# A slot table for each engine in the mixing and scan stage of an RWKV layer with routed experts

## The chip, the cores and the metric

One core of a Trainium2 chip runs the whole kernel. The metric is the device time in microseconds (us), as the median of several runs.

## The reference, cut to what matters

Input x is 2 sequences of 4096 tokens with 256 channels. The first layer mixes each token with the one before it, makes r, k, v and a decay w from four mixes, and runs a recurrence per head (16 heads of 16 channels). Then come a norm, an output product, a residual and a second norm. The second layer sends each token to 2 of 32 experts.

```python
xx = shift(x) - x
m = jnp.tanh((x + xx * maa_x) @ maa_w1)            # four parts of 32: w, k, v, r
xw = x + xx * (maa_w + mw);  xk = ...;  xv = ...;  xr = ...
r, k, v = xr @ W_r, xk @ W_k, xv @ W_v
w = exp(-exp(decay + tanh(xw @ decay_w1) @ decay_w2))
# per head, over time:
kv = outer(k_t, v_t);  y_t = r_t . (S + u * kv);  S = w_t * S + kv
x1 = layernorm(x + (layernorm(y) * g + b) @ W_o)
# router: softmax(x1 @ gate_w + gate_b), top 2 of 32 experts with 615 slots each
out = layernorm(x1 + weighted sum of gelu(x1 @ w1[e] + b1[e]) @ w2[e] + b2[e])
```

## The kernel before, in words

The kernel has three stages: mixing and scan with routing (`time_mix`, the first 1260 us or so), the experts, and a last norm. The change touches only the first. There the 8192 tokens are cut into 16 chunks of 512, channels on the partitions in two halves h. For a chunk, the recurrence is 32 scans of 128x512 on VectorE (DVE), two to a *pair*: 16 pairs p, four scans to a *quad* q.

For each pair TensorE (PE) spreads v over the state's rows (`spread_v`, into one of two banks `vb[:, p % 2]`), DVE multiplies that by k (L887) and scans (L894). For each quad GpSimd (POOL) multiplies the states by r (`multiply`, L1287) and PE sums that into `ypsum` (`reduce_y`, L629); after four quads PE adds the u term with `ident` (L635), and ScalarE (ACT) copies the half away (`keep_y`).

Around the scans of chunk i, two other jobs run in 32 *slots* s, two per pair: `stage_a` of chunk i+1 (all that comes before its scans) and `stage_c` of chunk i-1 (all that comes after). Each engine's instruction stream is written out by hand by the same loop: at slot s an engine issues those steps whose entry in a table is s. One table `AT` serves all engines for stage_a, with DVE and POOL one slot later for some steps or three (`LATER`), and one table `C_AT` serves all for stage_c. The engines work in order and meet only in semaphores.

Steps of stage_a: `x0, x1` (turns of x), `hid` (product, tanh, split into `hid_parts`), `mw0..mr1` (four mixes times two halves: PE product, then DVE or ACT, then POOL), `dw`, `K0..V1, R0, R1` (products), `e0, e1` (decay), `B0, B1` (the u term, `uT` on DVE), and `keep` (a flag that clears the carry at a sequence's start). All their products go through the two banks `pa`, by turns in the order of the table (`FA`), so a step's product waits until the step two before it has been taken out of the bank (`a_fill`).

Steps of stage_c: `turn` (y to tokens), `stat1, root1, norm1`, `back`, `wo` (output product), `z` (residual, DVE), `stat2, root2, norm2`, `x1T`, `gate`, `top` (choice of experts, DVE), `ratio` (ACT), `count` (PE), `place` (DVE), `scatter` (POOL with eight indirect DMAs). They share the one bank `pc`.

In `body` each engine's order within a pair is written out: DVE does slot 2p of stage_a, the pair's products and scans, slot 2p of stage_c, slot 2p+1 of stage_a, slot 2p+1 of stage_c. PE does the spread for the *next* pair, slot 2p of stage_a, a reduce (where one is due), slot 2p of stage_c, and slot 2p+1 of both. The spread for pair p+1 needs the scans of pair p-1.

```python
def spread_v(i, par, p):
    wait_from(pe, scanned, stage_value(i, NU, 2 * p - 2))
def a_fill(i, name):
    wait_from(pe, drained_sem(name), stage_value(i, NAB, FA[name] // 2))
```

SyncE's queue carries x, the residual rows, `v_stack` and the stored x1.

Of the kernel before, what the change touches and what calls it, by code (L numbers as in the profile page):

```python
# [101 lines left out]
def time_mix(nc, x_rows, sums, xe_dram, maa_x, maa_w, maa_k, maa_v, maa_r, maa_w1, maa_w2, decay,  # L102
# [29 lines left out]
    with ExitStack() as ctx:  # L132
# [179 lines left out]
        def per_chan(v):  # L312
# [153 lines left out]
        def _(pe):  # L466
# [87 lines left out]

            def c_fill(i, k):
                wait_from(pe, c_drained, stage_value(i, NCF, k))

            def stage_c(i, par, s):
                for k in range(2):
                    if s == C_AT["turn"] + k:  # L560
# [7 lines left out]
                    if s == C_AT["back"] + k:  # L568
# [7 lines left out]
                    if s == C_AT[f"wo{k}"]:  # L576
# [7 lines left out]
                    if s == C_AT["x1T"] + k:  # L584
# [7 lines left out]
                if s == C_AT["gate"]:  # L592
# [6 lines left out]
                if s == C_AT["count"]:  # L599
# [36 lines left out]

            def body(i, par, do_a, do_c):
                for p in range(NPAIR):

                    if p + 1 < NPAIR:  # L640
                        spread_v(i, par, p + 1)
                    elif do_a:
                        spread_v(i + 1, 1 - par, 0)
# [72 lines left out]
        def _(dve):  # L716
# [51 lines left out]
            def stage_a(i, par, s):  # L768
                if isinstance(i, int) and i == 0 and s == AT["mw0"] + 1:
                    late_constants()  # L770
                if s == 0 and not (isinstance(i, int) and i == 0):
# [3 lines left out]
                if s == AT["x1"] + 1:  # L775
# [5 lines left out]
                for f, n in enumerate(DVE_MIXES):  # L781
                    for h in range(NH):
                        if s == AT[f"m{n}{h}"] + 1:
# [7 lines left out]
                if s == AT["hid"] + LATER["hid"]:  # L791
# [3 lines left out]
                for h in range(NH):  # L795
                    if s == AT[f"V{h}"] + LATER["V"]:
# [4 lines left out]
                for h in range(NH):  # L801
                    if s == AT[f"B{h}"] + LATER["B"]:
# [13 lines left out]
            def stage_c(i, par, s):  # L816
                if s == C_AT["norm1"]:
                    invert(i, 0)
                for k in range(2):
                    if s == C_AT[f"z{k}"]:  # L820
# [8 lines left out]
                if s == C_AT["stat2"]:  # L829
# [7 lines left out]
                if s == C_AT["norm2"]:  # L837
                    invert(i, 1)
                if s == C_AT["top"]:
# [4 lines left out]
                if s == C_AT["top"]:  # L844
# [18 lines left out]
                if s == C_AT["place"]:  # L863
# [11 lines left out]

            def body(i, par, do_a, do_c):
                for p in range(NPAIR):
                    half = p // (NPAIR // NH)
                    q = p // 2
                    if do_a:  # L880
                        stage_a(i + 1, 1 - par, 2 * p)
# [16 lines left out]
                    if do_a:  # L898
                        stage_a(i + 1, 1 - par, 2 * p + 1)
# [97 lines left out]
        def _(act):  # L997
# [23 lines left out]
            def stage_a(i, par, s):  # L1021
                if isinstance(i, int) and i == 0 and s in FILL_SLOTS:
                    fill(FILL_SLOTS.index(s))
                if isinstance(i, int) and i == 0 and s == SLOTS - 1:
                    act.wait_ge(wo_kept, 3 * NH)
                    set_start(0, 0, 0)
                if s == 0:
# [7 lines left out]
                for h in range(NH):  # L1035
                    if s == AT[f"x{h}"]:
                        drain(i, f"x{h}")
                        act.activation(xT[:, h, 1:TC + 1], pa_of(f"x{h}"), ACT.Copy).then_inc(drained_sem(f"x{h}"), 1)
                if isinstance(i, int) and i == 0 and s == AT["mv0"]:
                    act.wait_ge(s_w, 16 * len(loads))  # L1040
                    act.wait_ge(s_const, N_CONST)
                if s == AT["hid"]:
# [5 lines left out]
                for f, n in enumerate(MIXES):  # L1048
                    for h in range(NH):
                        if s == AT[f"m{n}{h}"] and n not in DVE_MIXES:  # L1050
# [5 lines left out]
                if s == AT["dw"]:  # L1056
                    drain(i, "dw")
                    act.activation(hid_w[:], pa_of("dw")[0:DDEC, :], ACT.Tanh).then_inc(drained_sem("dw"), 1)
                for h in range(NH):
                    if s == AT[f"K{h}"]:  # L1060
# [4 lines left out]
                    if s == AT[f"V{h}"]:  # L1065
# [5 lines left out]
                    if s == AT[f"e{h}"]:  # L1071
# [7 lines left out]
                    if s == AT[f"R{h}"]:  # L1079
# [4 lines left out]
            def stage_c(i, par, s):  # L1084
                for k in range(2):
                    if s == C_AT["turn"] + k:
# [8 lines left out]
                    if s == C_AT["back"] + k:  # L1095
# [5 lines left out]
                    if s == C_AT["x1T"] + k:  # L1101
# [3 lines left out]
                if s == C_AT["stat1"]:  # L1105
# [7 lines left out]
                if s == C_AT["root1"]:  # L1113
# [3 lines left out]
                if s == C_AT["root2"]:  # L1117
# [3 lines left out]
                for which, (name, rows, ready) in enumerate((("norm1", y_tok, LN1_AT), ("norm2", x1, X1_AT))):  # L1121
                    if s == C_AT[name]:
# [9 lines left out]
                if s == C_AT["ratio"]:  # L1132
# [27 lines left out]

            def body(i, par, do_a, do_c):
                for p in range(NPAIR):
# [4 lines left out]
                    if p == LAG - 1 and do_c:  # L1167
# [704 lines left out]
```

## Time and profile before

| | us |
|---|---|
| median of 3 runs (2281.99 to 2285.14) | 2284.76 |
| the profiled execution, its own time | 2281.4 |
| the profiled execution, its span | 2279.7 |
| first scan of chunk 0 to last scan of chunk 15 | 50.0 to 1229.8 |

The mean granted clock of TensorE in the span is 0.935 of full speed. The span runs from the first to the last instruction in the trace; the execution's own time has 1.7 us around it. "Busy" leaves out waiting. Idle time of an engine that sets no end costs nothing. A wait is named with the instruction that ended it.

### The profile page before, as it was taken

The page shows a single profiled execution, that of the slowest core. Times are in us where ns is not written, and L with a number is a line of the kernel's source. Part 1 is how long each engine was busy: PE and PEld are TensorE (multiplying, and loading weights), DVE is VectorE, ACT ScalarE, POOL GpSimd, SP SyncE. Part 2 cuts the span into 40 slices and gives each one's busy share as a digit, 9 for nine tenths or more (in the row PEclk, how much of TensorE's full clock was granted, in tenths as well). Part 3 has the DMA queues.
Part 4 walks back from the last instruction along what each step waited for, and adds up shares of the span by engine and source line. Part 5 has one row for each costly group of instructions (what it writes and reads, how often), then busy time and mean ns, then how long its engine had stood idle before and what let it go on. Part 6 is the DMA issues. An engine that isn't in the chain of part 4 may idle for free. (4 is left out here: it accounts for less than half of the span.)

```text
span 2279.7 us, 30795 instructions
## 1 busy us (share of the span) xinstructions
PE 1916.2 (84%) x9894; PEld 1331.5 (58%) x9894; DVE 1819.9 (80%) x3070; ACT 1089.3 (48%) x2115; POOL 1374.2 (60%) x942
## 2 busy tenths in 40 slices
PE   7787788778887888788865499999999999999980
PEld 3333343334343343334323499999999999999980
DVE  4999999999999999999996466666666666666655
ACT  2244455435543554445432355555555555555546
POOL 4777788777877787778874144444444444454430
PEclk9999999999998999999977699999999999999995
DMA  9821211121112111111120255555555554455437
GB/s 237 213 52 47 65 38 47 47 65 47 47 37 62 49 42 48 49 53 35 41 71 30 84 124 124 123 123 123 121 121 120 118 120 119 119 119 118 120 60 295
DMA packets 160602, 209.28 MB, mean 92 GB/s; under 512 B 12828, under 2 KB 136128, under 8 KB 160512
## 3 DMA queue, kind: packets, MB, share of 16 engines
q1 hardware_dynamic: 106176, 143.07, 21.6%
q0 software_dynamic: 28672, 34.78, 8.9%
q10 hardware_dynamic: 25664, 30.35, 4.9%
q8 instruction: 41, 0.67, 0.1%
q14 instruction: 49, 0.40, 0.1%
HBM read 118.65 MB, written 75.53 MB: 85 GB/s over the span
## 5 line engine op out<-in xcount | busy, mean ns | idle before, releaser
L894 DVE TENSOR_TENSOR_SCAN S<-wT,S,vb 128x512 f32<-128x512 f32 x512 | 624.7, 1261 | 0.0
L1287 POOL TENSOR_TENSOR prod<-S,rT 128x2048 f32<-128x2048 f32 x128 | 536.8, 4200 | 137.5 <-DVE S L894 136.8
L1541 PE MATMUL up<-x_parts,w_parts 128*128 128x308 f32 x3072 | 464.7, 308 | 1.9 <-DVE x_parts L1656 1.9
L1556 PE MATMUL down<-w_parts,h_parts 128*128 128x512 f32 (+1 forms) x1280 | 452.2, 396 | 0.0
L1541 PEld LDWEIGHTS up<-x_parts,w_parts 128*128 128x128 f32 x3072 | 439.8, 189 | 4.6 <-issue 2.2
L1618 POOL TENSOR_TENSOR ye<-ye,weight 128x256 f32<-128x256 f32 (+1 forms) x155 | 191.7, 1237 | 371.3 <-DVE ye L1715 371.3
L1594 ACT ACTIVATE h_full<-up,b_now 128x616 f32<-128x616 f32 x256 | 198.5, 776 | 432.0 <-PE up L1541 366.3
L1626 POOL DMA_INDIRECT sums<-ye,sum_at x160 | 281.6, 1760 | 159.9 <-POOL ye L1618 132.6
L1701 DVE TENSOR_TENSOR h_parts<-h_full,h_parts 128x616 fp32r<-128x616 f32 x256 | 206.6, 807 | 195.2 <-ACT h_parts L1594 195.0
L1559 PE MATMUL down<-w_parts,h_parts 128*128 128x256 f32 (+1 forms) x1280 | 357.3, 279 | 0.0
L887 DVE TENSOR_TENSOR vb<-vb,kT 128x512 f32<-128x512 f32 x512 | 327.6, 685 | 25.0 <-PE vb L619 24.7
L619 PE MATMUL vb<-v_stack,pick_v 128*128 128x512 f32 x512 | 211.3, 497 | 111.9 <-DVE S L894 111.9
L1556 PEld LDWEIGHTS down<-w_parts,h_parts 128*128 128x128 f32 (+1 forms) x1280 | 235.1, 184 | 65.0 <-DVE h_parts L1701 7.8
L1559 PEld LDWEIGHTS down<-w_parts,h_parts 128*128 128x128 f32 (+1 forms) x1280 | 235.4, 184 | 0.0
L629 PE MATMUL ypsum<-prod,sum_y 128*32 128x512 f32 x1024 | 159.0, 697 | 63.8 <-POOL prod L1287 34.4
L619 PEld LDWEIGHTS vb<-v_stack,pick_v 128*128 128x128 f32 x512 | 92.2, 206 | 202.6 <-DVE S L894 147.4
L1594 ACT ACTIVATE h_parts<-up,b_now 128x616 fp32r<-128x616 f32 x256 | 196.3, 767 | 0.0
L525 PE MATMUL pa<-hid_parts,maa_w_sb 128*128 128x512 f32 x384 | 141.1, 475 | 23.4 <-DVE hid_parts L793 13.0
L1273 POOL TENSOR_TENSOR xm<-xm,xT 128x512 f32<-128x512 f32 x128 | 137.9, 1086 | 21.6 <-DVE xm L788 16.6
L1320 POOL DMA_INDIRECT expert_in_rows<-x_row,put_slot x120 | 118.3, 986 | 48.5 <-issue 35.5
L1711 DVE TENSOR_TENSOR ye<-down,b_sb 128x256 f32<-128x256 f32 (+1 forms) x160 | 68.0, 425 | 90.7 <-PE down L1559 89.5
L525 PEld LDWEIGHTS pa<-hid_parts,maa_w_sb 128*128 128x128 f32 x384 | 74.9, 211 | 82.7 <-issue 27.3
(232 smaller groups left out, 2673.1 us busy)
## 6 DMA issues: line engine op xcount, KB each, us to landing
w_raw<-in_L_ffn_w_dram SPq DMA_DIRECT2D x32, 1024.0 KB, 7.4
xm<-in_L_ffn_w_dram SPq DMA_DIRECT2D x32, 1024.0 KB, 11.0
expert_in_rows<-y_tok ACTq DMA_DIRECT2D x30, 652.5 KB, 9.2
v_stack<-v_parts SPq DMA_DIRECT2D x64, 256.0 KB, 4.5
xe<-expert_in_rows SPq DMA_DIRECT2D x31, 522.0 KB
x_tok<-in_L_attn_x_dram SPq DMA_DIRECT2D x16, 512.0 KB, 3.8
x_res<-in_L_attn_x_dram SPq DMA_DIRECT2D x16, 512.0 KB, 3.8
rows<-sums SPq DMA_DIRECT2D x16, 512.0 KB, 6.0
```

What stands on the lines that cost most here:

```text
L525: last = pe.matmul(pa_of(f"m{n}{h}"), w2_sb[:, wp, f, h * P:(h + 1) * P], hid_parts[:, hp, :], start=k == 0, stop=k == 2)
L619: pe.matmul(vb[:, p % 2, g, :], pick_v[:, j % JG, :], v_stack[:, par, half, j // JG, :], start=True, stop=True).then_inc(vb_full, 1)
L887: dve.tensor_tensor(vb[:, p % 2, g, :], vb[:, p % 2, g, :], kT[:, par, half, :], ALU.mult).then_inc(kv_done, 1)
L894: dve.tensor_tensor_scan(line[:, 1:TC + 1], wT[:, par, half, :], vb[:, p % 2, g, :], line[:, 0:1], ALU.mult, ALU.add).then_inc(scanned, 1)
L1287: pool.tensor_tensor(prod[:, q % 2], S[:, q % RING, :, 0:TC], rT[:, par, half, None, :].to_broadcast([P, QUAD, TC]), ALU.mult).then_inc(pr ...
L1541: last = pe.matmul(up[:, f % 2, half, 0:HC], w1_parts[:, par, wp, k, f * P:(f + 1) * P], x_parts[:, par, xp, k, half * HC:(half + 1) * HC] ...
L1556: pe.matmul(down[0:m, (par * TILES + t) % 2, :, :], h_parts[:, 0, f, t * P:t * P + m], w2_parts[:, par, :, f, :], start=f == 0, stop=False)
L1559: last = pe.matmul(down[0:m, (par * TILES + t) % 2, 0, :], h_parts[:, 1, f, t * P:t * P + m], w2_parts[:, par, 0, f, :], start=False, stop ...
L1594: act.activation(out.rearrange("p (a b) -> p a b", a=2), up[:, f % 2, :, 0:HC], ACT.Gelu, bias=b1_now[:, par, f:f + 1]).then_inc(gelu_done, 1)
L1618: pool.tensor_tensor(ye[0:m, par, t, :], ye[0:m, par, t, :], weight[0:m, par, t:t + 1].to_broadcast([m, C]), ALU.mult).then_inc(y_weighed, 1)
L1626: pool.indirect_dma_start(out=sums[:, :], out_offset=bass.IndirectOffsetOnAxis(ap=sum_at[0:m, par, t:t + 1], axis=0), in_=ye[0:m, par, t, ...
L1701: dve.tensor_tensor(h_parts[:, 1, f, :], h_full[:, f % 2, :], h_parts[:, 0, f, :].bitcast(F32), ALU.subtract).then_inc(h_low, 1)
```

## The change

Each engine gets a table of its own for stage_a (`AT` for PE, `ACT_AT`, `DVE_AT`, `POOL_AT`) and for stage_c (`C_PE`, `C_ACT`, `C_DVE`, `C_POOL`). `keep_y` stands at other pairs. PE's reduce stands behind slot 2p+1 of stage_a instead of ahead of slot 2p of stage_c. A step of stage_a may have a negative slot, which is a slot of the body before (only `keep` has one); `run_a` serves that.

```diff
-        AT = {"x0": 0, "x1": 1, "hid": 2, "mw0": 5, "mw1": 6, "mk0": 7, "mk1": 8, "mv0": 9, "mv1": 10, "dw": 11,
-              "K0": 12, "K1": 13, "V0": 15, "V1": 16, "mr0": 18, "mr1": 19, "e0": 20, "e1": 21, "R0": 23, "R1": 24,
-              "B0": 27, "B1": 28}
+        AT = {"x0": 0, "x1": 0, "hid": 1, "mw0": 5, "mw1": 5, "mk0": 7, "mk1": 8, "mv0": 9, "mv1": 10, "dw": 11,
+              "K0": 12, "K1": 12, "V0": 15, "V1": 16, "mr0": 17, "mr1": 19, "e0": 21, "e1": 22, "R0": 23, "R1": 24,
+              "B0": 27, "B1": 29}
+        ACT_AT = {"x0": 1, "x1": 1, "hid": 2, "mv0": 7, "mv1": 10, "dw": 11, "K0": 12, "K1": 12, "V0": 15, "V1": 16,
+                  "mr0": 18, "mr1": 19, "e0": 19, "e1": 21, "R0": 26, "R1": 26}
+        DVE_AT = {"keep": -1, "xx": 1, "hid": 4, "mw0": 6, "mw1": 7, "mk0": 7, "mk1": 9, "V0": 18, "V1": 19, "B0": 31,
+                  "B1": 31}
+        POOL_AT = {"mw0": 6, "mw1": 7, "mk0": 8, "mk1": 9, "mv0": 10, "mv1": 11, "mr0": 17, "mr1": 20, "R0": 24,
+                   "R1": 25}
+        EARLY = 3
-        LATER = {"hid": 3, "V": 3, "B": 3}
-        C_AT = {"turn": 6, "stat1": 8, "root1": 10, "norm1": 12, "back": 14, "wo0": 17, "z0": 18, "wo1": 19,
-                "z1": 20, "stat2": 21, "root2": 22, "norm2": 23, "x1T": 25, "gate": 27, "top": 28, "ratio": 28,
-                "count": 30, "place": 30, "scatter": 31}
+        C_PE = {"turn0": 5, "turn1": 7, "back0": 15, "back1": 18, "wo0": 19, "wo1": 20, "x1T0": 26, "x1T1": 26,
+                "gate": 28, "count": 29}
+        C_ACT = {"turn0": 4, "turn1": 7, "stat1": 8, "root1": 8, "norm1": 13, "back0": 16, "back1": 16, "root2": 20,
+                 "norm2": 25, "x1T0": 26, "x1T1": 26, "ratio": 27}
+        C_DVE = {"inv1": 13, "z0": 20, "z1": 22, "stat2": 22, "inv2": 24, "top": 30, "place": 31}
+        C_POOL = {"scatter": 31}
+        KEEP_Y = 2
+        KEEP_Y0 = 11
...
         def chunks(eng, body, stage_a, tail):
-            for s in range(SLOTS):
+            for s in range(-EARLY, SLOTS):
                 stage_a(0, 0, s)
+                if s >= 0:
+                    stage_a(1, 1, s - SLOTS)
...
+            def run_a(i, s):
+                stage_a(i + 1, (i + 1) % 2, s)
+                if i + 2 < NCHUNK:
+                    stage_a(i + 2, i % 2, s - SLOTS)
...
+                    def reduce():
+                        if p in (LAG - 4, LAG - 2) and do_c:
+                            reduce_y(i - 1, 1 - par, NQ + (p - LAG) // 2)
+                        if p >= LAG and (p - LAG) % 2 == 0:
+                            reduce_y(i, par, (p - LAG) // 2)
+
+                    spread()
                     if do_a:
-                        stage_a(i + 1, 1 - par, 2 * p)
-
-                    if p in (LAG - 4, LAG - 2) and do_c:
-                        reduce_y(i - 1, 1 - par, NQ + (p - LAG) // 2)
-                    if p >= LAG and p % 2 == 0:
-                        reduce_y(i, par, (p - LAG) // 2)
+                        run_a(i, 2 * p)
                     if do_c:
                         stage_c(i - 1, 1 - par, 2 * p)
                     if do_a:
-                        stage_a(i + 1, 1 - par, 2 * p + 1)
+                        run_a(i, 2 * p + 1)
+                    reduce()
                     if do_c:
                         stage_c(i - 1, 1 - par, 2 * p + 1)
...
-                    if p == LAG - 1 and do_c:
+                    if p == KEEP_Y and do_c:
                         keep_y(i - 1, 1)
-                    if p == LAG + 2 * QH:
+                    if p == KEEP_Y0:
                         keep_y(i, 0)
```

Every other edit puts an engine's own table in the place of the shared one. In ACT's stage_a the fills of chunk 0 (DMAs that clear the experts' rows) now stand behind the drains of x0 and x1 within a slot.

## Rows read from the trace of the kernel before

**Rows 1.** The page, busy time of each engine.
```profile
PE 1916.2 (84%) x9894; PEld 1331.5 (58%) x9894; DVE 1819.9 (80%) x3070; ACT 1089.3 (48%) x2115; POOL 1374.2 (60%) x942
```
**Rows 2.** Busy by stretch: us, PE, PEld, DVE, ACT, POOL, PEclk, DMA, GB/s.
```profile
565.70:639.40 73.70, 58.62 (x246) 28.64 (x246) 69.95 (x109) 35.54 (x89) 59.24 (x39) 0.96 0.17 50
```
**Rows 3.** Waits of DVE, 50 to 1230 us: total, times, longest.
```profile
DVE vb L887 <- PE vb L619: 24.7, 27, 2.2
DVE rstd L814 <- ACT rstd L1119: 10.6, 14, 0.8
DVE xm L788 <- issue: 9.7, 15, 0.7
DVE v_parts L799 <- ACT v_full L1070: 4.8, 13, 0.4
```
**Rows 4.** Timeline of DVE: start, us, instruction, idle before it and who ended it.
```profile
184.88 2.44 DVE L894 TENSOR_TENSOR_SCAN S<-wT,S,vb 128x512 f32<-128x512 f32 x2
...
551.52 1.30 DVE L887 TENSOR_TENSOR vb<-vb,kT 128x512 f32<-128x512 f32 x2 [1.71 <-PE vb L619]
...
577.02 0.75 DVE L788 SCALAR_TENSOR_TENSOR xm<-pa,mu,xx 128x512 f32<-128x512 f32 x1 [0.65 <-issue]
...
598.52 1.30 DVE L887 TENSOR_TENSOR vb<-vb,kT 128x512 f32<-128x512 f32 x2 [1.00 <-PE vb L619]
...
629.76 0.29 DVE L841 TENSOR_TENSOR logits<-pc,gate_bias 128x128 f32<-128x128 f32 x1
...
632.39 0.29 DVE L862 TENSOR_TENSOR hits<-onehot 128x128 bf16<-128x128 f32 x1
...
634.40 2.44 DVE L894 TENSOR_TENSOR_SCAN S<-wT,S,vb 128x512 f32<-128x512 f32 x2
...
1159.90 2.44 DVE L894 TENSOR_TENSOR_SCAN S<-wT,S,vb 128x512 f32<-128x512 f32 x2
```
**Rows 5.** Timeline of PE in two chunks.
```profile
541.98 3.52 PE L541 MATMUL pa<-xm,wr_sb 128*128 128x512 f32 x4 [1.78 <-POOL xm L1273]
...
562.43 1.22 PE L619 MATMUL vb<-v_stack,pick_v 128*128 128x512 f32 x2 [3.61 <-DVE S L894]
...
568.20 1.88 PE L510 MATMUL pa<-xT,maa_w_sb 128*128 128x512 f32 x4
...
593.39 1.96 PE L541 MATMUL pa<-xm,wk_sb 128*128 128x512 f32 x4 [1.26 <-POOL xm L1273]
...
597.69 1.03 PE L619 MATMUL vb<-v_stack,pick_v 128*128 128x512 f32 x2
```
**Rows 6.** Timeline of POOL, 560 to 600 us.
```profile
562.45 4.19 POOL L1287 TENSOR_TENSOR prod<-S,rT 128x2048 f32<-128x2048 f32 x1 [6.74 <-DVE S L894]
...
580.66 4.22 POOL L1287 TENSOR_TENSOR prod<-S,rT 128x2048 f32<-128x2048 f32 x1
...
591.11 2.13 POOL L1273 TENSOR_TENSOR xm<-xm,xT 128x512 f32<-128x512 f32 x2
```
**Rows 7.** Timeline of ACT, 616 to 622 us.
```profile
616.95 1.28 ACT L1119 ACT_TABLE_LOAD   x1
...
620.50 0.84 ACT L1126 ACTIVATE offset<-minus_mean,rstd 128x1 f32<-128x1 f32 x4
...
621.37 2.08 ACT L1130 ACTIVATE x_row<-x_row,offset,rstd 128x256 f32<-128x256 f32 x4
```
**Rows 8.** Timeline of PE, the steps x1T1 and B0.
```profile
626.41 0.66 PE L589 MATMUL pc<-ident,x_row 128*128 128x128 f32 x4 [0.22 <-ACT yT L1103]
626.90 1.02 PE L552 MATMUL pa<-xx,sum_own 128*128 128x512 f32 x2
```
**Rows 9.** Timeline of DVE, after the last scans of chunk 15.
```profile
1239.50 0.76 DVE L906 BATCH_NORM_STATS2 stats<-pa 128x6 f32<-128x256 f32 x2 [8.63 <-PE pa L665]
```
**Rows 10.** PE by 4 us stretch: us, PE busy, PEclk, DMA, GB/s.
```profile
560.00:564.00 4.00, 1.57 (x5) 0.78 0.00 0
```

More of the change, by code:

```diff
@@ L559, in stage_c @@
                 for k in range(2):
-                    if s == C_AT["turn"] + k:
+                    if s == C_PE[f"turn{k}"]:
                         c_fill(i, k)
@@ L567, in stage_c @@
                         last.then_inc(c_full, 1)
-                    if s == C_AT["back"] + k:
+                    if s == C_PE[f"back{k}"]:
                         c_fill(i, 2 + k)
@@ L583, in stage_c @@
                         last.then_inc(c_full, 1)
-                    if s == C_AT["x1T"] + k:
+                    if s == C_PE[f"x1T{k}"]:
                         c_fill(i, 6 + k)
@@ L598, in stage_c @@
                     last.then_inc(c_full, 1)
-                if s == C_AT["count"]:
+                if s == C_PE["count"]:
                     c_fill(i, 9)
@@ L768, in stage_a @@
             def stage_a(i, par, s):
-                if isinstance(i, int) and i == 0 and s == AT["mw0"] + 1:
-                    late_constants()
-                if s == 0 and not (isinstance(i, int) and i == 0):
+                if s == DVE_AT["keep"] and i > 0:
                     dve.tensor_scalar(keep_now[:, par:par + 1], keep[:, bass.ds(i, 1)], 1.0, None, ALU.mult
                                       ).then_inc(keep_set, 1)
-                if s == AT["x1"] + 1:
+                if isinstance(i, int) and i == 0 and s == DVE_AT["mw0"]:
+                    late_constants()
+                if s == DVE_AT["xx"]:
                     wait_drained(dve, i, "x0")
@@ L790, in stage_a @@
                                                      ).then_inc(drained_sem(f"m{n}{h}"), 1)
-                if s == AT["hid"] + LATER["hid"]:
+                if s == DVE_AT["hid"]:
                     dve.wait_ge(hid_split, stage_value(i, 1, 1))
@@ L836, in stage_c @@
                         dve.bn_aggr(mv[:, t, :], stats[:, t, :]).then_inc(s_dve, 1)
-                if s == C_AT["norm2"]:
+                if s == C_DVE["inv2"]:
                     invert(i, 1)
-                if s == C_AT["top"]:
+                if s == C_DVE["top"]:
                     dve.wait_ge(c_full, stage_value(i, NCF, 9))
@@ L843, in stage_c @@
                                       ).then_inc(c_drained, 1)
-                if s == C_AT["top"]:
+                if s == C_DVE["top"]:
                     dve.wait_ge(c_drained, stage_value(i, NCF, 9))
@@ L1021, in stage_a @@
             def stage_a(i, par, s):
[L1022 to L1027, printed above, removed]
+                if s == ACT_AT["x0"]:
                     wait_from(act, mixed, stage_value(i, MIX * NH, 0))
@@ L1035, in stage_a @@
                 for h in range(NH):
-                    if s == AT[f"x{h}"]:
+                    if s == ACT_AT[f"x{h}"]:
                         drain(i, f"x{h}")
                         act.activation(xT[:, h, 1:TC + 1], pa_of(f"x{h}"), ACT.Copy).then_inc(drained_sem(f"x{h}"), 1)
-                if isinstance(i, int) and i == 0 and s == AT["mv0"]:
+                if isinstance(i, int) and i == 0 and s in FILL_SLOTS:
+                    fill(FILL_SLOTS.index(s))
+                if isinstance(i, int) and i == 0 and s == SLOTS - 1:
+                    act.wait_ge(wo_kept, 3 * NH)
+                    set_start(0, 0, 0)
+                if isinstance(i, int) and i == 0 and s == ACT_AT["mv0"]:
                     act.wait_ge(s_w, 16 * len(loads))
                     act.wait_ge(s_const, N_CONST)
-                if s == AT["hid"]:
+                if s == ACT_AT["hid"]:
                     drain(i, "hid")
@@ L1049, in stage_a @@
                     for h in range(NH):
-                        if s == AT[f"m{n}{h}"] and n not in DVE_MIXES:
+                        if n not in DVE_MIXES and s == ACT_AT[f"m{n}{h}"]:
                             drain(i, f"m{n}{h}")
@@ L1085, in stage_c @@
                 for k in range(2):
-                    if s == C_AT["turn"] + k:
+                    if s == C_ACT[f"turn{k}"]:
                         act.wait_ge(c_full, stage_value(i, NCF, 1 + k))
@@ L1094, in stage_c @@
                         ins.then_inc(c_drained, 1)
-                    if s == C_AT["back"] + k:
+                    if s == C_ACT[f"back{k}"]:
                         act.wait_ge(c_full, stage_value(i, NCF, 3 + k))
@@ L1100, in stage_c @@
                         ins.then_inc(c_drained, 1)
-                    if s == C_AT["x1T"] + k:
+                    if s == C_ACT[f"x1T{k}"]:
                         act.wait_ge(c_full, stage_value(i, NCF, 7 + k))
@@ L1116, in stage_c @@
                                    ).then_inc(root_done, 1)
-                if s == C_AT["root2"]:
+                if s == C_ACT["root2"]:
                     act.wait_ge(s_dve, stage_value(i, NCH, LN1_AT + 2 * TPC))
@@ L1291, in stage_c @@
             def stage_c(i, par, s):
-                if s == C_AT["scatter"]:
+                if s == C_POOL["scatter"]:
                     pool.wait_ge(fresh_set, stage_value(i, 1, 1))
```

75 lines of the change are left out of this document (44 added, 31 removed).

## The prediction, made before the changed kernel had run

> **What bounds the kernel now.** I read the page first. VectorE (DVE) is busy 80% of the span and TensorE 84% [rows 1], but those are averages over two stages. The slices show the first 1230 us with DVE at nine tenths or more, and the experts after them with TensorE there. The change touches only the first stage. In the stretches by chunk, DVE is busy 69.95 of 73.7 us, TensorE 58.6, GpSimd (POOL) 59.2 and ScalarE (ACT) 35.5 [rows 2]. So DVE sets this stage, and what can be gained is its idle time. The waits of DVE from 50 to 1230 us give that in one view [rows 3]: 24.7 + 10.6 + 9.7 + 4.8 and four smaller lines of 3.2 together, in all 53.0 us.
>
> The DVE timeline tells where they sit. Call T the end of the scans of pair 15. From the scans at 184.88 to those at 1159.90 are 13 chunks, 75.0 us each [rows 4]. In the chunk from 562.4 to 636.8 (74.5 us) DVE stands 0.65 before the first xm (it has just made hid_parts, and TensorE must still do the third pass) and 1.00 before pair 8; by the view of the waits it also stands 0.37 a time before v_parts and 0.76 before the second reciprocal, and a little before pair 12. In 5 of the 13 chunks that last wait is between 1.6 and 1.9 instead (1.71 at 551.52), and the TensorE timeline says why: at 541.98 four passes for R took 3.52 us at the lower clock, against 1.96 for the four passes at 593.39 [rows 4, 5].
>
> The wait of 1.00 before pair 8 has another root. POOL works without a pause from T: the product of quad 7 (4.19), the scatter with its eight indirect DMAs, the product of quad 0 at 580.66, and the adds of mixes k at 591.11, which end at T+30.9 [rows 6]. TensorE stands 1.26 for them, then does K0, a reduce, K1, and only then the spread for pair 8, at 597.69 [rows 5]. So the stretch from T to pair 8 is set by POOL, and a DVE that merely arrives there earlier gains nothing.
>
> **The change part by part.** Nothing is computed more or less. Each engine runs the same work at other slots, so I cost it by the order on each engine, with durations from these rows and, for pieces under 1.2 us, from their neighbours in the same timelines. One pair of DVE takes 3.54 us (two products, 1.30 together, and two scans, 2.44, which overlap a little).
>
> *The routing step (top, 629.76 to 632.68, 2.92 us) and B0 (0.6)* move from before pair 15's scans to after them. This moves 3.5 us of DVE work from before T to after it. The amount is the same, but POOL's chain starts at T, so DVE now reaches pair 8 later against it. After T come top 2.9, B0 and B1 1.2, keep 0.1, place 1.0: pair 0 starts at T+5.2. Then 8 pairs (28.3), xx 1.1, hid_parts 0.6, four xm 2.6, a reciprocal 0.1: pair 8 at T+37.9. POOL must wait for place until T+5.2 instead of starting the scatter at T+4.2, so its adds end at T+31.9 and the spread comes at T+37.1 at the latest. The 1.00 is gone, because DVE is no longer early; without this move the 0.65 below would only lengthen that wait.
>
> *hid_parts from after pair 2's scans to before pair 2* puts 3.5 us of scans between it and the first xm: the 0.65 (9.7 in all) is gone, if hid is there. x0, x1 and hid now follow one another on TensorE, but count (slot 29) makes TensorE stand until the hits are made, T+2.9. Then two spreads to T+5.0, x0 and x1 to T+6.7, ACT's copies to T+7.3, hid (twice 1.88, overlapping, 3.6) to T+11.0, tanh and copy to T+12.3. DVE asks at T+13.4: 1.1 us of cover.
>
> *keep one slot earlier, and ACT's x slots:* ACT no longer waits for keep, which was off DVE's path. *POOL's table* leaves the order of its instructions as it was (r's first mix at slot 17 instead of 19 still lies between the products of quads 3 and 4): zero, and the trace would show another order if I misread it. *The fills* stay in the same slots of the first chunk's lead-in, where the order of mixing work on each engine doesn't change either: zero.
>
> *wo, z, stat2, root2 and the second reciprocal:* a whole pair of scans now lies between stat2 and that reciprocal, so its 0.76 (10.6 in all) goes. V0 and V1 sit at slots 18 and 19 as before, but TensorE forms V0 right behind the spread and ACT takes it ahead of the back turn, at about T+40.7 with DVE asking at T+41.5: the 4.8 goes.
>
> *reduce behind slot 2p+1, e1 to slot 22:* pair 10 on TensorE is wo1, e0, reduce and ident, without e1 (1.1). The spread for pair 12 is there at about T+55.9, DVE asks at T+56.5. Margins of 0.4 to 0.9 remain for pairs 11 to 14.
>
> *root2 between e0 and e1 on ACT* puts a table load in front of e1; the number of loads per chunk stays four, as the first tanh after it needs none. The load took 1.28 us [rows 7]. With all of it behind e1's arrival at T+57.0, e1's bank is free at T+59.0, and TensorE, after the spread for pair 13, asks for it at T+59.7: zero; without that cover it would cost its 1.28 per chunk, 18 us.
>
> *The new wait.* ACT's R0 and R1 moved to slot 26, behind norm2 (offsets 0.84, rows 2.08 [rows 7]), which waits for the reciprocal at T+60.1. ACT is through with R1 at T+65.0, the x1T turns with ACT's two copies run to T+66.4 (each turn 0.66) and B0 takes 1.02 [rows 8], all in pair 13, ahead of the spread for pair 15. That spread starts at T+67.4 and serves DVE 0.5 later; DVE asks at T+67.2. Wait 0.7 per chunk, 14 chunks: 9.8 us. Bounds: 0 (the queue is 0.7 faster) and 1.9 per chunk, the largest wait for a spread in a steady chunk now.
>
> *Clock.* TensorE's margins are now below 1 us at several pairs, and a four-pass group at the lower level takes 1.56 longer [rows 5]. Today such stretches cost 5 waits of about 1.6 in 13 chunks, 0.6 per chunk. I take 0.8 per chunk for them and for small lateness, 11 us; bounds 0 and 2.9.
>
> *The last chunk:* its top now lies after the last scans, where DVE idles 8.63 us anyway [rows 9] and POOL is busy with quad 7's product for 4.2: 2.9 us gained. Place is ready about when that product ends, so the tail behind it keeps its length.
>
> The sum: 2281.4 (the profiled execution's own time; its span is 2279.7) - 53.0 - 2.9 + 9.8 + 11 = 2246.3. The profiled execution lies 3.4 below the median of the runs, so the forecast is 2249.
>
> **The rivals.** *A, hid comes late (slower).* TensorE stands about 2.6 us after T, right before x and hid. It stands 3.61 there today [rows 5], and the granted clock was 0.78 in the 4 us stretch around it [rows 10]. If the whole of hid runs at the lower level it takes 3.5 longer, x and the spreads 1.5, and DVE waits 5.0 - 1.1 = 3.9 before pair 2: 55 us over 14 chunks, 2304. Against it: hid itself ran at the upper level after today's longer standstill (four passes in 1.88 [rows 5]). It decides above 2.2 us of mean lateness. The Trainium skill (TensorE: Matmul & The Clock Gate, Part 1) says the throttled clock is the default and activity releases it; the dips after today's standstill agree. *B, given back in small change (about the same).* The spreads for pairs 11 to 14 are each 0.7 late: 2.1 per chunk, 29 us, 2278. For it: in-order TensorE and margins of 0.4 to 0.9; against it: nearly every long wait of TensorE in these pairs ends before the asking pair. *C, the pair 15 wait does not arise*, since the queue needs less than I added up: 9.8 less and a little of the clock's share, 2236.
>
> **How the numbers follow.** Forecast 0.60 (its own range 2240 to 2262), C 0.14, B 0.15, A 0.11. B straddles the line: 0.2% of the time, 4.6 us, is about what a measurement of this kernel tells from no change. Faster: 0.60 + 0.14 + 0.09 = 0.83; within: 0.06; slower: 0.11. The low end takes both unknown costs at nothing, 2281.4 - 55.9 + 3.4 = 2229; the high end, 2279, takes in B and leaves A out.
>
> **What would show it.** DVE's period falls from 75.0 to about 72.5. Its waits before xm, reciprocal and v_parts vanish; top stands after pair 15's scans; TensorE's count waits for the hits; one wait for a spread remains, before pair 15. Wrong: a DVE wait before hid_parts (A), spread waits before pairs 11 to 14 (B), or a wait before pair 8 still there.

## The result and the profile after

The change makes the kernel faster, by less than half of what was forecast. The kernel after takes 2266.82 us (median of 4 runs, 2265.22 to 2267.39), the kernel before 2283.95 (4 runs, 2281.99 to 2285.14). The ratio is 0.9925 with a 95% interval of 0.9914 to 0.9937: 17.1 us gained, 35 forecast. The time lies inside the range given, at 2229 to 2279, but the forecast's own narrower range (2240 to 2262) missed it. The profiled execution has a span of 2265.2 us, 14.5 below that of the kernel before; the ledger below is made of these two.

The first line of the page of the kernel after answers to [rows 1]:

```profile
PE 1897.8 (84%) x9894; PEld 1336.0 (59%) x9894; DVE 1846.9 (82%) x3070; ACT 1079.0 (48%) x2115; POOL 1363.5 (60%) x942
```

The number of instructions of every engine is as before. But VectorE is busy 27.0 us longer (1819.9 in [rows 1]). The same 3070 instructions, and more time: some of them take longer, and the gain is what is left over. Next come the waits of DVE from 50 to 1230 us, in the columns of [rows 3]:

```profile
DVE hid_parts L815 <- ACT hid_parts L1075: 13.6, 9, 1.8
DVE stats L933 <- PE pa L688: 4.8, 1, 4.8
DVE vb L914 <- PE vb L633: 1.1, 3, 0.4
DVE scratch L889 <- PE pc L622: 0.7, 1, 0.7
```

All four lines of [rows 3] are gone or nearly so (vb 24.7 to 1.1, rstd, xm and v_parts to nothing). One is new, hid_parts with 13.6; stats lies behind the last scans and was 8.63 there [rows 9]. A reader who stops here expects a gain of nearly 40 us. What ate it is in no view of waits. The view of the groups by line, first of the kernel before, then of the kernel after, shows it (columns: count, busy us, mean ns of one, idle before):

```profile
L853 DVE TENSOR_TENSOR gap<-top 128x4 f32<-128x4 f32 x15 | 2.2, 147 | 0.0
```
```profile
L875 DVE TENSOR_TENSOR gap<-top 128x4 f32<-128x4 f32 x15 | 40.9, 2728 | 0.0
```

gap is the difference of the two best logits of each row, four numbers a partition, in the middle of the routing step. It went from 0.147 to 2.728 us, 38.7 us in all. The timelines of DVE and of POOL in the kernel after, around the end of pair 15's scans, tell what it does in that time:

```profile
546.82 2.44 DVE L921 TENSOR_TENSOR_SCAN S<-wT,S,vb 128x512 f32<-128x512 f32 x2
...
550.76 0.18 DVE L874 FIND_INDEX8 top_i<-top,logits 128x8 uint32<-128x32 f32 x1
550.87 2.65 DVE L875 TENSOR_TENSOR gap<-top 128x4 f32<-128x4 f32 x1
...
1212.93 3.88 DVE L875 TENSOR_TENSOR gap<-top 128x4 f32<-128x4 f32 x1
```
```profile
549.34 4.15 POOL L1320 TENSOR_TENSOR prod<-S,rT 128x2048 f32<-128x2048 f32 x1 [0.39 <-DVE S L921]
...
1212.64 4.15 POOL L1320 TENSOR_TENSOR prod<-S,rT 128x2048 f32<-128x2048 f32 x1 [4.13 <-PE ypsum L643]
```

POOL's product of quad 7 begins at 549.34 and ends at 553.49; gap ends at 553.52. In the last chunk the product ends at 1216.79 and gap at 1216.81. So gap, whatever its size, ends when the product ends: in all 15 chunks its end lies 0.01 to 0.03 us behind that of the product. In the kernel before, the routing step stood ahead of pair 15's scans; there the product of quad 6 was over at 630.18 and gap came at about 631.5.

The hid step is late in 9 of the chunks. One of them, in the timelines of PE and then of DVE of the kernel after:

```profile
554.67 0.18 PE L619 MATMUL pc<-seen,ones 128*128 128x32 bf16 x1 [5.75 <-issue]
...
555.05 2.05 PE L633 MATMUL vb<-v_stack,pick_v 128*128 128x512 f32 x4
556.90 1.91 PE L512 MATMUL pa<-ident,x_tok 128*128 128x128 f32 x8
559.54 3.70 PE L523 MATMUL pa<-xT,maa_w_sb 128*128 128x512 f32 x4 [0.73 <-ACT xT L1060]
563.08 1.88 PE L525 MATMUL pa<-xT,w_before 128*128 128x512 f32 x4
```
```profile
566.24 0.69 DVE L815 TENSOR_TENSOR hid_parts<-pa,hid_parts 128x512 fp32r<-128x512 f32 x1 [1.18 <-ACT hid_parts L1075]
```

TensorE stands 5.75 us for the hits, which stand behind gap, and then runs the spreads, x and the first half of hid at the lower clock (granted clock 0.50 of full speed from 554.6 to 563.1; 3.70 us for four passes). The second half runs at full speed (1.88) in this chunk, and took 2.25 in the next.

Busy by stretch of the two kernels, from DVE's first scan to the end of the last scans of pair 15 (T of chunk 15), and behind it; first before, then after (columns as in [rows 2]):

```profile
49.99:1229.88 1179.89, 934.82 (x3768) 444.26 (x3768) 1115.16 (x1694) 535.45 (x1346) 916.57 (x561) 0.92 0.21 58
...
1229.88:2279.70 1049.82, 945.85 (x6034) 870.67 (x6034) 683.98 (x1333) 538.32 (x743) 431.65 (x343) 0.95 0.49 123
```
```profile
50.32:1211.33 1161.01, 915.32 (x3742) 449.00 (x3746) 1137.97 (x1676) 524.13 (x1342) 905.53 (x561) 0.93 0.21 59
...
1211.33:2265.20 1053.87, 946.58 (x6064) 870.14 (x6056) 688.42 (x1350) 539.34 (x747) 431.93 (x343) 0.95 0.48 123
```

Length less DVE's busy time is its idle time: 64.7 us before, 23.0 after. With that the ledger closes:

| term | forecast, us | in the two profiles, us |
|---|---|---|
| DVE's idle time in the stretch | -53.0 + 9.8 + 11 = -32.2 | -41.7 |
| the last chunk's top leaves the stretch | -2.9 | -2.9 |
| gap in the 14 other chunks (37.0 less 2.1) | 0 | +34.9 |
| rest of DVE's busy time in the stretch | 0 | -9.1 |
| ahead of the first scan | 0 | +0.3 |
| behind the last scans | 0 | +4.1 |
| sum | -35.1 | -14.4 |

The -9.1 is what remains of the busy time, spread over many lines (uT from 20.4 to 19.2 us is the largest). Part of it is that an instruction that follows another without a stop starts about 0.1 us before that one ends; it was not separated further. The average period, from T to T of the steady chunks, fell from 75.0 to 74.3 us.

### The profile page after: what moved, and what is told of

Read it like the earlier page. It is cut to its first block and busy times, and to the rows that moved or that the text cites. A ratio compares the mean times of both kernels' runs of the same rounds, so it can differ in the third digit from the quotient of the medians.

```text
span 2265.2 us, 30809 instructions
## 1 busy us (share of the span) xinstructions
PE 1897.8 (84%) x9894; PEld 1336.0 (59%) x9894; DVE 1846.9 (82%) x3070; ACT 1079.0 (48%) x2115; POOL 1363.5 (60%) x942
## 5 line engine op out<-in xcount | busy, mean ns | idle before, releaser
L643 PE MATMUL ypsum<-prod,sum_y 128*32 128x512 f32 x1024 | 143.2, 633 | 1.0 <-ACT y_sum L1187 0.7
L538 PE MATMUL pa<-hid_parts,maa_w_sb 128*128 128x512 f32 x384 | 114.2, 420 | 30.5 <-DVE v_parts L821 28.3
L1304 POOL TENSOR_TENSOR xm<-xm,xx 128x512 f32<-128x512 f32 x64 | 81.6, 1275 | 58.4 <-ACT xm L1082 58.4
```

The lines of the kernel that those rows point to most:

```text
L643: last = pe.matmul(ypsum[32 * g:32 * g + 32, :], sum_y[:, jj, :], prod[:, q % 2, g, :], start=jj == 0, stop=False)
```

## The experiments

Each kernel ran on the same chip as runs of the kernel before, and its ratio is to those. e1 to e4 ran together, then e5, e6, e7 and e9, then e10, e12 and e14. All of them compute the whole of it.

**e1: the routing step behind the scans, alone.** The kernel before with

```
-  "gate": 27, "top": 28, "ratio": 28, "count": 30, "place": 30, "scatter": 31}
+  "gate": 27, "top": 30, "ratio": 30, "count": 30, "place": 31, "scatter": 31}
```

> The kernel before, with the routing step alone moved behind the scans of pair 15 (top, ratio and count at slot 30, place at 31). Theory of the shared path: the subtraction gap, which reads two tensors of SBUF, cannot run beside POOL's product of quad 7, so it takes about 2.65 us here instead of 0.15; place comes later, the 1.00 before pair 8 goes, and the chunk is 74.0 to 76.0 us where it was 75.0. The prediction's theory (the move costs nothing): gap stays at 0.15 and the chunk falls by the 1.0 of pair 8 to about 74.0, some 15 us in all with the last chunk's top.

Measured: 2295.61 us, ratio 1.0046 (1.0029 to 1.0062). One part of the change alone makes the kernel slower by 10.8 us, and gap has 2647 ns in it (groups by line of e1 from 50 to 1230 us, which leaves out the last chunk's gap, then its waits):

```profile
L853 DVE TENSOR_TENSOR gap<-top 128x4 f32<-128x4 f32 x14 | 37.1, 2647 | 0.0
```
```profile
DVE rstd L814 <- ACT rstd L1119: 10.5, 14, 0.8
DVE vb L887 <- PE vb L619: 7.3, 4, 4.1
```

The waits for a spread fell from 24.7 to 7.3, the way the forecast said of this part; gap took 35.0 us more in these 14 chunks (37.1, less 14 times 0.147). The chunk took 75.9 us on average, in the expected range.

**e2: POOL's product held back.** The kernel after; POOL waits for the hits before the product of quad 7:

```
+  if p == NPAIR - 1 and do_c:
+      pool.wait_ge(s_dve, stage_value(i - 1, NCH, HITS_AT))
```

> The changed kernel; POOL starts quad 7's product only when the hits are made, so that no POOL instruction runs beside the routing step. Theory of the shared path: gap falls from 2.65 to 0.15, the hits come 2.5 us sooner, and with them x and hid, so most of the 13.6 us before hid_parts goes too; but POOL's chain starts 2.9 us after T, its adds of mixes k end near T+35 and a wait of about 2 us before pair 8 comes back. Chunk about 73 us instead of 74.2, kernel 2245 to 2255. Rival (gap is slow for a reason of its own): gap stays at 2.65, POOL is 5 us later, and the kernel is slower than the changed one, above 2285.

Measured: 2236.32 us, ratio 0.9784 (0.9767 to 0.98), 30 us under the kernel after by one added wait. DVE and POOL of e2:

```profile
545.65 0.14 DVE L875 TENSOR_TENSOR gap<-top 128x4 f32<-128x4 f32 x1
```
```profile
546.94 4.23 POOL L1320 TENSOR_TENSOR prod<-S,rT 128x2048 f32<-128x2048 f32 x1 [3.19 <-DVE hits L884]
```

gap is back at 0.14. The product starts 3.19 us late, which costs part of the gain: the waits for spreads are 15.1 us, for hid 8.4. The time lies 9 us below the expected 2245 to 2255: the wait before pair 8, expected at 2 us a chunk, was 0.3 to 0.4 in 7 chunks and 1.1 to 4.1 in only five.

**e3: the routing step with one SBUF source.** The kernel after; the logits are written back to the PSUM bank and read there by max, the index search and the compares, and ScalarE makes gap:

```
-  dve.tensor_tensor(gap[:], top[:, :, 1], top[:, :, 0], ALU.subtract)
-  dve.tensor_tensor(onehot[:, c], expert_id..., row_experts[:, :, c:c + 1]..., ALU.is_equal)
+  dve.tensor_tensor(onehot[:, c], raw, top[:, :, c:c + 1]..., ALU.is_equal)
+  dve.tensor_tensor(hits[:], raw, top[:, :, 1:2]..., ALU.is_ge)
...
+  act.activation(gap[:, t:t + 1], top[:, t, 0:1], ACT.Identity, bias=top[:, t, 1:2], scale=-1.0)
```

> The changed kernel; the routing step reads at most one tensor of SBUF in each DVE instruction: the logits are written back into their PSUM bank, maxima and indices are taken from there, the two one-hot rows are compared from the logits with the two maxima, hits from one comparison with the second, and gap is made by ACT in four small activations. Theory of the shared path: no instruction of the routing step waits for POOL, the step takes about 3 us instead of 5.3, POOL's product still starts at T, hid arrives before DVE asks, and the chunk is 70.8 to 72, the kernel 2220 to 2238. Rival (any DVE instruction on SBUF at this place waits for POOL, or the lock only moves to the next): one of the one-hot rows or the cast takes over 2 us and the kernel stays within 8 us of the changed one.

Measured: 2252.06 us, ratio 0.9858 (0.9841 to 0.9874). Better, but the block had only moved one instruction on, to the cast of the expert numbers (eight a partition, one source), 173 ns in the kernel after. DVE of e3:

```profile
545.66 2.48 DVE L878 CAST x_row<-top_i 128x8 f32<-128x8 uint32 x1
```
```profile
L878 DVE CAST x_row<-top_i 128x8 f32<-128x8 uint32 x15 | 35.0, 2334 | 0.5
```

The product began at 543.96 and took 4.15; the cast ends 0.03 behind it. So "two sources in SBUF" was too narrow a reading, and the number for e3, 2220 to 2238, fell with it. The rival named the cast, but it allowed 8 us of gain at most, and 15 were measured: of these, 8.5 are VectorE's (gap and cast took 43.5 us together in the kernel after, the cast 35.0 here) and 4.2 a shorter wait for hid (9.4 after 13.6).

**e4: the product in four pieces.** The kernel after; the product of quad 7 is issued as four instructions of 128x512.

```
+  if q == NQ - 1:
+      for g in range(QUAD):
+          last = pool.tensor_tensor(prod[:, q % 2, g, :], S[:, q % RING, g, 0:TC], rT[:, par, half, :], ALU.mult)
```

> The changed kernel; POOL's product of quad 7 is made by four instructions of 128x512 in place of one of 128x2048. Theory of the shared path, held for a whole instruction: gap waits at most for one piece, 1.1 us, but each further DVE instruction with two tensors of SBUF (two one-hot rows, hits) may wait for a piece again: the step is between 0 and 1.5 us shorter than with one product, the kernel 0 to 20 us faster. Rival (gap waits for POOL's product to be complete, as for a result): no change in the end of gap, product and kernel within 3 us of the changed kernel.

Measured: 2266.29 us, ratio 0.9916 (0.9899 to 0.9933), the time of the kernel after, at the lower edge of the expected gain of 0 to 20 us, where the rival's "no change" lies too. The durations decide between them: the block is dealt out in slices instead of at once (e4, groups by line):

```profile
L880 DVE TENSOR_TENSOR onehot<-expert_id,x_row 128x128 f32<-128x128 f32 x30 | 20.9, 735 | 0.5
L877 DVE CAST x_row<-top_i 128x8 f32<-128x8 uint32 x15 | 15.5, 1033 | 0.5
L875 DVE TENSOR_TENSOR gap<-top 128x4 f32<-128x4 f32 x15 | 14.6, 972 | 0.0
```

The rival (gap waits for the whole product, as for a result) is out, for gap now takes 0.97 and ends with the first piece (549.92 and 549.90). Three kinds of instruction each wait for the piece that is running; 972 - 147, 1033 - 173 and twice 735 - 288 make 2.58 us a chunk, what gap alone had lost.

**e7: the routing step without any blocked instruction.** e3, and POOL makes the cast itself in its scatter:

```
-  dve.tensor_copy(row_experts, top_i[:, :, 0:2]).then_inc(s_dve, 1)
+  pool.tensor_copy(row_experts, top_i[:, :, 0:2]).then_inc(experts_set, 1)
```

> The kernel of e3 (the logits written back to the PSUM bank, max, index search and the one-hot steps reading it there, gap made by four small activations of ScalarE), and in addition the cast of row_experts made by GpSimd in its scatter instead of by VectorE. The results are the same. Theory (what costs is any VectorE instruction of the routing step that needs SBUF while GpSimd's product of quad 7 runs, now the cast with 2.33 us x15 = 35.0 us): with the cast gone from VectorE, no instruction of the step is longer than beside an idle GpSimd, chunks take 70.8 to 72.0 us, and the time is 2215 to 2240. Rival (the block is handed to whatever instruction comes next, whatever its operands): a one-hot step or hits takes about 2.3 us, and the time stays at e3's 2252.

Measured: 2210.85 us (2210.74 to 2210.97), ratio 0.9678 (0.9663 to 0.9693), 73 us under the kernel before and 56 under the kernel after: it beats both. The expectation, 2215 to 2240 with chunks of 70.8 to 72.0, had the cause right and the gain too small. The busy row of e7 and its timelines of DVE and PE around T:

```profile
50.57:1156.98 1106.41, 891.10 (x3742) 434.47 (x3746) 1096.66 (x1648) 534.39 (x1397) 905.86 (x575) 0.96 0.23 62
```
```profile
529.04 2.44 DVE L919 TENSOR_TENSOR_SCAN S<-wT,S,vb 128x512 f32<-128x512 f32 x2
...
533.13 0.47 DVE L879 TENSOR_TENSOR onehot<-pc,top 128x128 f32<-128x128 f32 x2
533.52 0.28 DVE L881 TENSOR_TENSOR hits<-pc,top 128x128 bf16<-128x128 f32 x1
...
535.98 1.28 DVE L912 TENSOR_TENSOR vb<-vb,kT 128x512 f32<-128x512 f32 x2
...
544.21 0.66 DVE L817 TENSOR_TENSOR hid_parts<-pa,hid_parts 128x512 fp32r<-128x512 f32 x1
```
```profile
533.90 0.18 PE L621 MATMUL pc<-seen,ones 128*128 128x32 bf16 x1 [2.75 <-issue]
...
537.14 1.96 PE L525 MATMUL pa<-xT,maa_w_sb 128*128 128x512 f32 x4 [0.85 <-ACT xT L1058]
538.94 1.88 PE L527 MATMUL pa<-xT,w_before 128*128 128x512 f32 x4
```

DVE idles 9.8 us in 1106.4; the period is 70.04 to 70.06 in all chunks but the first three and the last. The hits come 3.0 us earlier, TensorE stands 2.75 instead of 5.75 us, hid runs at the upper clock, and the wait for it is gone as well. POOL's product starts where it did. The rival (the block falls on the next instruction, whatever that is) is out.

**e9: the routing step back ahead of the scans.** The kernel after with "gate" 27 and "count" 30 in C_PE, "ratio" 28 in C_ACT and "top" 28 in C_DVE.

> The kernel after with its routing step moved back ahead of pair 15's scans (VectorE's top at slot 28, ScalarE's ratio 28, TensorE's gate at 27 and count at 30); all other tables stay as in the change. In the kernel after, GpSimd's product of quad 6 runs until 0.4 us before quad 7 is ready, so ahead of pair 15's scans it is running too. Theory (what counts is which product runs beside gap, not on which side of the scans the step stands): gap still takes 1.5 to 2.7 us and the time is within 10 us of the kernel after, 2257 to 2277. Rival (only the place behind the last scans is at fault): gap takes 0.15 us, some 38 us go, and the time is 2225 to 2235.

Measured: 2277.96 us, ratio 0.9967 (0.9954 to 0.998), just above the end of the expectation's range. The mean of gap, 0.62 us, was under the expected 1.5 to 2.7, but the mechanism holds in its detail. DVE and POOL of e9:

```profile
592.62 1.29 DVE L914 TENSOR_TENSOR vb<-vb,kT 128x512 f32<-128x512 f32 x2 [2.70 <-PE vb L633]
...
622.77 0.29 DVE L863 TENSOR_TENSOR logits<-pc,gate_bias 128x128 f32<-128x128 f32 x1 [0.88 <-PE pc L610]
...
624.49 0.65 DVE L875 TENSOR_TENSOR gap<-top 128x4 f32<-128x4 f32 x1
```
```profile
620.94 4.18 POOL L1320 TENSOR_TENSOR prod<-S,rT 128x2048 f32<-128x2048 f32 x1
```

gap meets the last 0.63 us of another product, that of quad 6, and again ends with it (625.14 against 625.12). It pays the rest of whatever product is running. The 38.7 us are gone, all but 7, and the kernel is still 11 us slower than the kernel after, because two waits are back: DVE waits 0.88 for the gate's logits (15.6 us in all), and 2.70 for the spread of pair 8 (30.2 in all for spreads).

**e10, e12, e14: each place of the routing step in the form of e7.** e10 is the kernel before, e12 is e1, e14 is e9, each with e7's edits and nothing else.

> The kernel before, its tables untouched, with e7's form of the routing step (PSUM logits, gap by ScalarE, the cast by GpSimd). In the kernel before no instruction of that step ran beside a product, so only some 0.3 to 0.4 us of VectorE's work a chunk leaves. Theory (e7's gain over the kernel after is the block that went): 2277 to 2284, a gain of at most 7 us. Rival (e7's form is cheaper in itself, wherever it stands): 15 us or more are gained here too.

> The kernel of e1 (the kernel before with only the routing step behind pair 15's scans) with e7's form of the routing step. e1 had 37.1 us in gap and came out 10.8 us above the kernel before. Theory (the move by itself gains what the forecast said, the wait before pair 8, and the block took it back): gap's 37 us and some 5 of work go, 2250 to 2260. Rival (VectorE arrives 2.6 us earlier at pair 8 and waits there for GpSimd's chain instead): 2275 to 2285.

> The kernel of e9 (the kernel after with the routing step back ahead of pair 15's scans) with e7's form of the routing step; against e7 it differs only in where that step stands. e9's gap took 0.62 us and its waits for the gate's logits (15.6) and for spreads (30.2) do not hang on the block. Theory (the step's place behind the scans is needed for the rest of the change's gain, once the block is gone): 2260 to 2272, some 50 us above e7. Rival (with the block gone the place does not matter): within 10 us of e7, 2205 to 2220.

Measured: e10 2283.79 us, ratio 0.9996 (0.9986 to 1.0005). e12 2251.96, ratio 0.9852 (0.9835 to 0.9868). e14 2262.82, ratio 0.9901 (0.9884 to 0.9918). All three lie where the theory put them. The waits for spreads of e10, then of e12:

```profile
DVE vb L885 <- PE vb L621: 32.9, 25, 3.1
```
```profile
DVE vb L885 <- PE vb L621: 8.7, 7, 2.2
```

With e1, e7 and e9 they make a table (medians, us):

| | tables of before, step ahead | tables of before, step behind (e1, e12) | tables of after, step ahead (e9, e14) | tables of after, step behind |
|---|---|---|---|---|
| the kernel's own routing step | 2284 | 2296 | 2278 | 2267 |
| the form of e7 | 2284 (e10) | 2252 (e12) | 2263 (e14) | 2211 (e7) |

Read along the lower line, the move gains 32 us in the tables of before and 52 in those of after. Read along the upper line it loses 11 and gains 11. e7's form gains no time where no product runs beside the step (e10), so nearly all of its 56 us are the block and what hung on it. Not quite all may be: VectorE's busy time up to the last scans fell by 4.5 us in e10 too (1110.7 after 1115.2), and there the waits for spreads grew from 24.7 to 32.9 and took it back. In e7 these waits come to 1.1 us, so some 5 of the 56 us can be the shorter form.

**e5: hid_parts one slot earlier, alone.** The kernel before with `LATER = {"hid": 2, ...}` instead of 3.

> The kernel before with one number changed: VectorE makes hid_parts one slot earlier, ahead of pair 2's products instead of behind its scans. Nothing else moves. The forecast's theory (the stretch from T to pair 8 is set by GpSimd): the wait of 0.65 before the first xm goes, 9.7 us in all, and the wait before pair 8, 1.00 in the chunk shown, grows by about the same; the time stays within 0.1% of the kernel before. The rival (these waits add up independently): the wait before pair 8 stays as it is and the kernel gains 8 to 10 us, a ratio of 0.996.

Measured: 2289.1 us, ratio 1.002 (1.001 to 1.0029). Neither the theory's 0.1% nor the rival's gain. The waits of e5:

```profile
DVE vb L887 <- PE vb L619: 25.8, 23, 2.5
DVE hid_parts L793 <- ACT hid_parts L1047: 13.5, 15, 2.5
```

The wait of 9.7 before xm turned into one of 13.5 for hid itself, which with the tables of before comes too late for the new place. So e5 doesn't test whether an earlier hid would only lengthen the wait before pair 8. It shows that this edit needs hid's earlier slots on the other engines.

**e6: hid_parts behind pair 2's scans in the kernel after.** One number, `"hid": 5` instead of 4 in DVE_AT.

> The kernel after with one number changed: VectorE makes hid_parts behind pair 2's scans, as before the change, instead of ahead of pair 2's products. Theory (hid reaches VectorE at about T+17, too late for its new place by up to 1.8 us, 13.6 us in all, and 3.5 us of scans would cover that): the wait for hid goes, and the wait before the first xm, 0.6 to 0.7 a chunk, comes back in its place, 10 us; the time is 0 to 6 us under that of the kernel after. Rival (TensorE's third pass and its lower clock make the wait before xm longer than in the kernel before): 1 us or more a chunk, and the time is equal or up to 6 us above.

Measured: 2324.5 us, ratio 1.0178 (1.0164 to 1.0191). A miss by far: 58 us above the kernel after where 0 to 6 below was expected. DVE and PE of e6:

```profile
592.26 1.30 DVE L914 TENSOR_TENSOR vb<-vb,kT 128x512 f32<-128x512 f32 x2 [1.45 <-PE vb L633]
...
597.44 0.75 DVE L810 SCALAR_TENSOR_TENSOR xm<-pa,mu,xx 128x512 f32<-128x512 f32 x1 [0.94 <-issue]
...
605.16 0.75 DVE L810 SCALAR_TENSOR_TENSOR xm<-pa,mu,xx 128x512 f32<-128x512 f32 x1 [2.78 <-issue]
```
```profile
596.55 2.08 PE L538 MATMUL pa<-hid_parts,maa_w_sb 128*128 128x512 f32 x4 [3.17 <-DVE hid_parts L815]
598.55 1.94 PE L643 MATMUL ypsum<-prod,sum_y 128*32 128x512 f32 x8
```

The late hid doesn't hide behind pair 2, for the spread of that pair stands behind hid in TensorE's order too (1.45). Then TensorE stands 3.17 for hid_parts, runs the next steps at the lower clock (eight reduce passes 1.94, against 1.07 elsewhere in e6), and the third xm waits 2.78. Over the stage the waits before xm come to 51.9 us and those for spreads to 19.9, where the kernel after has 14.7 for hid and spreads together: 57 us more, which is the loss. I had moved one DVE instruction and forgotten what TensorE has queued behind it.

## Why the prediction was wrong, and where it was right

*The step that failed* is the first of the parts, the routing step: a cost that the sum put at nothing. It was moved at its old price: "This moves 3.5 us of DVE work from before T to after it. The amount is the same". Right behind T the product of quad 7 runs for 4.19 us beside it [rows 6]. The text saw that product, set it against DVE's place as a chain, and never asked whether the two can run at once. gap then takes 2.73 instead of 0.15 us. That is 38.7 us, and more than the whole forecast gain. e2, e3, e4, e7 and e9 show it from five sides, and in e9 and e3 too gap and the cast end 0.01 to 0.04 us behind a product in 14 chunks. The Trainium skill (SBUF — State Buffer, Who interferes with whom) has the rule: VectorE and GpSimd share a pair of interfaces to SBUF, an exclusive one; a VectorE instruction with two inputs in SBUF can't run beside a GpSimd instruction that reads SBUF, and the later one stands until the first is done. The trace agrees, with 550.87 + 2.65 against 549.34 + 4.15. The same section says that casts can enter a mode that takes the pair. That fits the cast of e3, though no run here shows in which mode it ran.

*The last chunk*, in part the same cause: forecast as 2.9 gained with a tail of equal length. The 2.9 left the stretch, but gap's 3.88 lay in front of hits, count and place, and everything behind the last scans grew by 4.1. In e7, without the block, it is still 2.4 longer than in the kernel before (1052.2 after 1049.8). The cause of these 2.4 stays open.

*The waits of 53.0 that go:* right. xm, rstd and v_parts are at nothing, vb at 1.1 of 24.7. The claim on pair 8, that POOL's chain sets it and the routing step behind T is what frees it, is borne out: e10 has 13 waits before pair 8, 15.5 us in all, and e12, which differs by that move alone, has none; e9, with the step ahead, waits 2.70 there. The size was taken too small: the forecast gave this move some 17 us (1.00 a chunk and the last chunk's 2.9), and e12 gains 32 on e10, for the waits before pair 12 became fewer and shorter as well (24.2 us less for spreads in all). The chain was put at T+37.1 for TensorE's spread and DVE at T+37.9. In e7 the spread ends at T+36.1 and DVE starts pair 8 at T+37.3 (T at 531.48):

```profile
566.83 0.73 PE L635 MATMUL vb<-v_stack,pick_v 128*128 128x512 f32 x2
```
```profile
568.74 1.26 DVE L912 TENSOR_TENSOR vb<-vb,kT 128x512 f32<-128x512 f32 x2
```

*hid:* forecast ready at T+12.3, asked for at T+13.4. In the kernel after it is ready at T+17.0 to T+17.6 in the 9 chunks that wait and asked for at T+15.8, 13.6 us in all. In e7, with the hits at T+2.4, it is ready at T+10.6 (542.07, T at 531.48) and asked for at T+12.7. So rival A happened in small, by its own mechanism (TensorE stands, then hid at the lower clock). The block lengthened the stand, but it is not the whole cause, and this is a second step that failed. In e2 the block is gone and the hits reach TensorE at T+2.9, as forecast (546.96, T at 544.05). It has stood 3.25 us by then, hid's halves take 3.75 and 2.39 us where the forecast charged 3.6 for both, and DVE waits for hid in 11 chunks, 0.64 us in most, 8.4 in all. The cover of 1.1 us was not there. The forecast set against A that hid ran at the upper level after today's stand; but there 5.8 us lie between the end of the stand and hid (562.43 and 568.20 [rows 5]), in e2 3.8 (546.96 and 550.78).

*The new wait before pair 15,* 9.8 us: didn't arise, as rival C had it. In e7, where DVE is on time, the spread starts at T+65.1 and not at T+67.4 (526.48, T at 461.43). The second reciprocal came 0.8 sooner, at T+59.3. The rest is mostly ScalarE's two copies of R, which take 1.06 us together where I had charged 2.0.

*Clock and small lateness,* 11 us: mis-sized. Outside of hid, all waits for spreads come to 1.1 us in the kernel after and in e7. Rival B did not occur.

*e1 slot, root2, the fills, POOL's order:* costed at nothing, and no wait or other order shows there.

Put together: the forecast of waits was too high by 9.5 us net, the rest of DVE's work fell by 9.1 more than allowed for, and one instruction of 0.15 us was undercosted by 38.7. Without that one the time would have been below the forecast: e7, which has the same tables and some 5 us less work for DVE, runs at 2211, below the low end of the range. So the nearness of 2249 to the measured 2267 is partly luck: errors of both signs met in it.

## What to carry to other kernels

When a step is moved, look at what runs on VectorE and GpSimd at its new place, and price each small instruction of it at what remains of GpSimd's running instruction, unless its operands are known to keep off the shared interfaces. Such a block is in no list of waits: it shows as busy time of an instruction whose mean has changed, so compare the mean durations of the groups by line before and after. A move that loses alone can be half of a good change: here it cost 11 us by itself; once the block was out of the way it was worth 32 with the same tables and 52 with the tables of the change.

## What the hardware showed that was not expected

- An instruction on 4 numbers a partition took 2.65 us, in one case 3.88, because a product of 4.15 us ran on GpSimd; cutting the product in four (4.58 us in all) did not shorten what VectorE lost in sum (2.58 a chunk in both kernels).
- Moving the sources of gap and the compares to PSUM or to ScalarE freed these, but a cast of 8 numbers with one source then took 2.33 us. On VectorE and beside the product, the max, the index search and the compares from PSUM kept their usual time (e7: hits 0.28). So did the max and the index search with all their operands in SBUF, in the kernel after (0.18 each for the search at 550.76, as in the kernel before).
- The other way round VectorE seems to block GpSimd, too (read from the times, not tested): a GpSimd addition on 8 numbers took 1.26 us while VectorE's xx, with two inputs in SBUF, ran from 635.47 to 636.67. The row is of e9, and the small instructions ahead of it took 0.18 to 0.26. The kernel before has a copy of 4 numbers of 1.26 us at 641.95, beside xx from 641.96 to 643.16; in the kernel after that copy takes 0.18:

```profile
635.11 0.20 POOL L1337 TENSOR_TENSOR past<-past,pos 128x8 f32<-128x8 f32 x1
...
635.47 1.26 POOL L1340 TENSOR_TENSOR slot_f<-slot_f,past 128x8 f32<-128x8 f32 x1
```

- TensorE's clock after a stand: 2.75 us idle, and hid took 1.96 + 1.88 (e7); 3.25 us, and it took 3.75 + 2.39 (e2); 5.75 us, and it took 3.70 + 1.88 (the kernel after). The length of the stand alone does not order them. The granted clock over the stage went from 0.92 before to 0.93 after and 0.96 in e7.
